# Ordering the scatter-adds of a mixture-of-experts block by expert, with four row buffers

## The chip, the cores and the metric

The kernel runs on one core of one Trainium2 chip. A core has a matrix engine (TensorE, PE in the profile, with its weight loads as PEld), a vector engine (VectorE, DVE), a scalar engine (ScalarE, ACT), a general engine (GpSimd, POOL) that also writes the descriptors of indirect DMAs, an engine that only issues DMAs (SyncE, SP), and 16 DMA engines that move the data of all of them. The metric is the device time of one execution in microseconds (us); less is better.

## What is computed

A perceiver block on `x` (32 x 64 rows of 512 values, 2048 rows in all): cross-attention to a context, causal self-attention, and a feed-forward part with 16 routed experts and a shared one. The change touches only the routed experts. Cut to that, the reference is

```
tidx, tw = _route(x, router_weight, e_bias)          # 4 of 16 experts per row, and their weights
h  = silu(x @ gate_w[e].T) * (x @ up_w[e].T)          # per expert e, 256 wide
yo = h @ down_w[e].T
combine = zeros((T, E)).at[arange(T)[:, None], tidx].add(tw)
routed  = einsum('te,teh->th', combine, yo)
return routed + shared
```

Every row has four different experts, so its result is the sum of the shared part and four scaled rows.

## The kernel before

Attention and the shared expert come first and leave `x` plus the shared part in `out`, tile by tile (16 tiles of 128 rows). Meanwhile the router's choices are sorted into a list of blocks: a block is 128 places of one expert, the blocks of an expert follow each other, the last block of each expert is filled up with dummy rows, and the whole is rounded up to a multiple of four blocks. In the execution profiled there are 76 blocks.

Then the routed part runs block by block, with its work spread over five engines, each in its own program order:

- POOL (`pool_block`, L593) gathers the 128 normalised rows of a block with an indirect DMA (L587) into one of four buffers `xg` (`x_rows`, `XG = 4`), and scatters the 128 result rows of a block with an indirect DMA that adds into `out` (L591). Each DMA needs its list of rows copied beforehand (L584, `idxg` and `idxs`). In its turn for block b it gathers block b + 4, then waits, then scatters block b. As POOL works in order, a gather stands behind the scatter of the block before.
- PE (`pe_block`) does for block b the gate-up product (12 matmuls, into psQ or psR), the down product of block b - 1 (6 matmuls, into psO), the transposes of block b + 2's gathered rows (L1274, into psA) and the transposes of the hidden values (L1408). At the start of a group of blocks it reads a packed word into registers that says which expert each block has.
- ACT applies silu (L729), scales the result rows with their routing weights into `y_rows` (`scale_y`, L810) and copies transposed values; DVE multiplies (L967) and makes the low parts of split values.
- SP loads the next experts' raw weights (1.5 MB each, L482) as soon as one of two buffers is free. At the first block of an expert, ACT and DVE split the weights of the expert two further on into high and low parts (L801, L1238), which frees a buffer and releases a load.

The order of the scatters is kept by two semaphores, one for even and one for odd blocks (`sc_sem(q)`). Before the scatter of block b, POOL waits in

```
pool.wait_ge(sc_sem(1 - q), 16 * ((b + 1) // 2) if type(b) is int else 8 * (b + q))
```

until the scatter of block b - 1 has landed. Two adds in flight on the same row of `out` could lose one; rows of one expert are all different, dummy rows apart, those of two experts need not be. There are two buffers `y_rows`, and ACT waits until the scatter two blocks back has landed before it fills one again.

Of the kernel before, what the change touches and what calls it, by code (L numbers as in the profile page):

```python
# [20 lines left out]
ALU = mybir.AluOpType  # L21
ACT = mybir.ActivationFunctionType
AX = mybir.AxisListType
F32 = mybir.dt.float32
F32R = mybir.dt.float32r
I32 = mybir.dt.int32
P = 128
# [4 lines left out]
def perceiver_block(nc, x, ctx, ctxT, mask, WT, bqkv, rwT, ebias, ew, shw, out):  # L32
    B, TQ, D = x.shape
    TK = mask.shape[1]
    NT = B * TQ // P
# [5 lines left out]
    E = rwT.shape[1]  # L41
# [11 lines left out]
    NB = (NROW * K + E * (P - 1)) // P  # L53
    NB += NB % 2
    NSH = shw.shape[0]

    XG = 4

    CH = 4

# [4 lines left out]
    with ExitStack() as es:  # L65
        def sb(name, shape, dt=F32, stack=es):
            return stack.enter_context(nc.sbuf_tensor(name, shape, dt))
# [14 lines left out]
        acc = sb("acc", [P, NT, D])  # L82
# [82 lines left out]
        psO2 = psum("psO2")  # L165
        phase1.close()

# [21 lines left out]
        end_blk = sb("end_blk", [P, E])  # L192
        iota_b = sb("iota_b", [P, NB])
        block_cmp = sb("block_cmp", [P, NB, E])
        block_expert = sb("block_expert", [P, NB + 1])
        changes = sb("changes", [P, 3, NB])
# [5 lines left out]
        split_at = sb("split_at", [P, NB], I32)  # L202
# [3 lines left out]
        four_bits = sb("four_bits", [P, NB // XG])  # L206
        eight_bits = sb("eight_bits", [P, NB // XG - 1])
        experts_of = sb("experts_of", [P, NB // XG - 1], I32)
        pick = sb("pick", [P, NT, E])
        slot_f = sb("slot_f", [P, K, NT])  # L210
        slot_i = sb("slot_i", [P, NT, K], I32)
# [3 lines left out]
        entry = sb("entry", [P, NT, K, 2], I32)  # L215
        addr_st = [sb(f"addr_st{q}", [P, K], I32) for q in range(2)]
        entry_st = [sb(f"entry_st{q}", [P, K, 2], I32) for q in range(2)]
        y_rows = [sb(f"y_rows{q}", [P, D]) for q in range(2)]
        idxg = [sb(f"idxg{q}", [P, 1], I32) for q in range(XG)]
        idxs = [sb(f"idxs{q}", [P, 1], I32) for q in range(2)]  # L220
        spare = sb("spare", [P, 1])
        list_sb = sb("list_sb", [P, NB, 2], I32)

# [2 lines left out]
        psY = [psO, psO2]  # L226
# [4 lines left out]
        SPLIT_TILES = 4  # L231

        F_ADDR = 39
        F_TABLE = F_ADDR + 20

        SURE = NROW * K // P // XG - 1

# [12 lines left out]
        out_stored = sem("out_stored")  # L250
# [20 lines left out]
        finals_step = sem("finals_step")  # L271
# [74 lines left out]
        y_ready = sem("y_ready")  # L346
        idxg_ready = sem("idxg_ready")
        idxs_ready = sem("idxs_ready")
        xg_loaded = [sem(f"xg_loaded{q}") for q in range(XG)]
        rXT_done = sem("rXT_done")  # L350
        spare_ready = sem("spare_ready")
        scattered0 = sem("scattered0")
        scattered1 = sem("scattered1")
# [140 lines left out]
        def _(pool):  # L494
# [84 lines left out]
            def sc_sem(q):  # L579
                return (scattered0, scattered1)[q]  # L580

            def index(dst, b, done):

                pool.tensor_copy(dst[:], list_sb[:, bass.ds(b, 1), 0]).then_inc(done, 1)  # L584

            def gather(g):
                pool.indirect_dma_start(out=x_rows[g][:], out_offset=None, in_=xn3_dram,  # L587
                                        in_offset=bass.IndirectOffsetOnAxis(ap=idxg[g][:, 0:1], axis=0)).then_inc(xg_loaded[g], 16)

            def scatter(q):  # L590
                pool.indirect_dma_start(out=out, out_offset=bass.IndirectOffsetOnAxis(ap=idxs[q][:, 0:1], axis=0),  # L591
                                        in_=y_rows[q][:], in_offset=None, compute_op=ALU.add).then_inc(sc_sem(q), 16)

            def pool_block(b, m, first=False, more=True, next_index=True):

                q, g, after = m % 2, m % XG, (m + 1) % XG
                if more:

                    pool.wait_ge(idxg_ready, b + XG + 1)
                    pool.wait_ge(rXT_done, b + 1)  # L600
                index(idxs[q], b, idxs_ready)
                if more:
                    gather(g)
                if not first:

                    pool.wait_ge(sc_sem(1 - q), 16 * ((b + 1) // 2) if type(b) is int else 8 * (b + q))
                pool.wait_ge(idxs_ready, b + 1)
                pool.wait_ge(y_ready, b + 1)
                if next_index:

                    pool.wait_ge(xg_loaded[after], 16 * ((b + 1) // XG + 1) if type(b) is int else (16 // XG) * (b + 1 - after) + 16)
                    index(idxg[after], b + XG + 1, idxg_ready)
                elif not first:

                    pool.tensor_tensor(spare[:], zero_row[:, 0:1], zero_row[:, 1:2], ALU.add).then_inc(spare_ready, 1)
                scatter(q)

            pool.wait_ge(list_loaded, 16)
            pool.wait_ge(xn3_stored, 16 * NT)
# [3 lines left out]
            pool.wait_ge(idxg_ready, XG)  # L623
            for g in range(XG):
                gather(g)
            pool.wait_ge(xg_loaded[0], 16)
            index(idxg[0], XG, idxg_ready)

            pool.wait_ge(out_stored, 16 * NT)
            pool_block(0, 0, first=True)  # L630
            def pool_group(k):
                for m in range(XG):
                    pool_block(XG * k + 1 + m, 1 + m)
            last = last_group(pool)
            with pool.Fori(0, SURE - 1) as k:
                pool_group(k)
            with pool.Fori(SURE - 1, NB // XG - 2) as k:
                with pool.If(last - k > 1):
# [1 line left out]

            left = 2 * XG - 1
            for r in range(left):
                pool_block(XG * last + 1 + r - XG, 1 + r, more=r + XG < left, next_index=r + XG + 1 < left)

            for q in range(2):
                pool.wait_ge(sc_sem(q), (16 * XG // 2) * last + 16 * XG // 2)
# [2 lines left out]
        def _(act):  # L649
# [154 lines left out]
            def scale_y(b, q, first):  # L804

                act.wait_ge(rY_done, b + 1)
                if not first:

                    act.wait_ge((scattered0, scattered1)[q], 8 * (b - q))
                act.activation(y_rows[q][:], psY[q][:], ACT.Copy, scale=list_sb[:, bass.ds(b, 1), 1].bitcast(F32)).then_inc(y_ready, 1)  # L810

            def act_block(b, q, more, nxt, first=False, second=False):

                silu_unit(b, q, rGU_done, rsilu_ready, rh_ready, first)
                split_parts(nxt, (0,))
                if not first:
                    scale_y(b - 1, 1 - q, second)
                h_hi(b, rHT_done, rhh_ready)
                if more:
                    rx_hi(b + 2, q)  # L820
                split_parts(nxt, (1, 2, 3))
# [2 lines left out]
            rx_hi(1, 1)  # L824

            act.wait_ge(list_loaded, 16)
            act_block(0, 0, True, 2, first=True)
            for b in (1, 2, 3):
                act_block(b, b % 2, True, act.value_load(split_at[0:1, b:b + 1], min_val=0, max_val=31), second=b < 3)

            def act_two(k):
                three_splits = act.value_load(split_three[0:1, bass.ds(k, 1)], min_val=0, max_val=(1 << 15) - 1)
                for q in range(2):
                    act_block(2 * k + 2 + q, q, True, (three_splits >> 5 * (q + 1)) & 31)
            last = last_group(act)
            with act.Fori(1, SURE * XG // 2) as k:
                act_two(k)
            with act.Fori(SURE * XG // 2, NB // 2 - 2) as k:
                with act.If((XG // 2) * last - k > 0):
# [1 line left out]
            b = XG * last + XG - 2  # L841
# [5 lines left out]
        def _(dve):  # L847
# [45 lines left out]
            tt = dve.tensor_tensor  # L893
# [191 lines left out]
            def step(ins):  # L1085
                count[0] += 1
                ins.then_inc(finals_step, 1)
                dve.wait_ge(finals_step, count[0])
# [66 lines left out]
            def finals_packed():  # L1155


                step(dve.scalar_tensor_tensor(out=two[:], in0=split_f[:, 3:NB:2], scalar=32.0, in1=split_f[:, 2:NB - 1:2], op0=ALU.mult, op1=ALU.add))
                step(dve.scalar_tensor_tensor(out=split_three[:], in0=two[:], scalar=32.0, in1=split_f[:, 1:NB - 2:2], op0=ALU.mult, op1=ALU.add))

                n = NB // XG - 1
                step(dve.memset(four_bits[:, n:n + 1], 0.0))
                step(dve.scalar_tensor_tensor(out=two_bits[:], in0=changes[:, 2, 3:NB - 1:2], scalar=2.0, in1=changes[:, 2, 2:NB - 2:2], op0=ALU.mult, op1=ALU.add))
                step(dve.scalar_tensor_tensor(out=four_bits[:, 0:n], in0=two_bits[:, 1::2], scalar=4.0, in1=two_bits[:, 0::2], op0=ALU.mult, op1=ALU.add))
                step(dve.scalar_tensor_tensor(out=eight_bits[:], in0=four_bits[:, 1:n + 1], scalar=16.0, in1=four_bits[:, 0:n], op0=ALU.mult, op1=ALU.add))
                step(dve.scalar_tensor_tensor(out=experts_of[:], in0=eight_bits[:], scalar=16.0, in1=block_expert[:, 2:2 + XG * (n - 1) + 1:XG], op0=ALU.mult, op1=ALU.add))

                step(dve.tensor_scalar(more_f[:], end_blk[:, E - 1:E], -1.0 - SURE * XG, None, ALU.add))
                step(dve.tensor_copy(more_i[:], more_f[:]))
                step(dve.tensor_scalar(more_groups[:], more_i[:], XG.bit_length() - 1, None, ALU.logical_shift_right))  # L1170
                assert count[0] == F_TABLE, count

            def dve_shared(t, q, more, pieces=None, part=None):
# [85 lines left out]
            last = last_group(dve)  # L1259
# [313 lines left out]
```

## Time and profile before

| | |
|---|---|
| device time, median of 3 runs | 1031.32 us (1029.85 to 1033.64) |
| profiled execution, first to last instruction (span) | 1028.0 us |
| PE busy | 901.4 us, 88% of the span |
| DVE, ACT, POOL busy | 491.8, 356.9, 337.7 us |
| indirect scatters, gathers | 76 and 76 |

The page of the profile describes one execution; its span is 3.3 us shorter than the median of the timed runs. "Idle" times belong to the engine named in a row; what ended the wait is inferred from semaphores. PE's busy time is modelled and includes matmuls at either of its two clocks, so 88% does not say that PE is the bound in every stage.

### The profile page before, as it was taken

The numbers are of one execution on the slowest core, as the hardware profiler recorded it, in microseconds if no ns is written. First come the engines' busy times: TensorE is split into PE (matmuls) and PEld (weight loads), VectorE is DVE, ScalarE is ACT, GpSimd is POOL, SyncE is SP. The second block draws the span as 40 slices with busy tenths as digits, with TensorE's granted clock in tenths as the row PEclk, the third lists the DMA queues.
The fourth block names the chain that finished last, engine by engine and source line by source line (L and its number), as shares of the span: only waits on it lengthen the run. The fifth ranks groups of instructions, "written<-read, shape, count | busy, mean of one in ns | idle before, by whom it ended". The sixth has DMA issues, their size and how long they took to land.

```text
span 1028.0 us, 16898 instructions
## 1 busy us (share of the span) xinstructions
PE 901.4 (88%) x4244; PEld 650.3 (63%) x4245; DVE 491.8 (48%) x1253; ACT 356.9 (35%) x746; POOL 337.7 (33%) x474
## 2 busy tenths in 40 slices
PE   5899999999999977799996987798788897878984
PEld 1456666566666556588884766676676676657763
DVE  2557666676766666833353323522363223332250
ACT  1433333333333242122232333533463334433351
POOL 1000000000000000265663454554544556345552
PEclk8999999999999988999998999999988999899998
DMA  9866665676654604111115555745667455654553
GB/s 343 325 252 259 267 243 204 219 267 259 260 219 184 246 21 174 42 44 59 62 52 197 126 101 137 210 86 98 151 196 197 89 101 128 158 129 96 98 92 46
DMA packets 42196, 165.42 MB, mean 161 GB/s; under 512 B 7872, under 2 KB 8128, under 8 KB 35392
## 3 DMA queue, kind: packets, MB, share of 16 engines
q1 hardware_dynamic: 23104, 125.26, 33.2%
q0 software_dynamic: 19072, 39.93, 20.5%
q8 instruction: 9, 0.15, 0.1%
q14 instruction: 11, 0.09, 0.0%
HBM read 131.98 MB, written 33.18 MB: 161 GB/s over the span
## 4 chain that ended last, share of the span: by engine, by line
DMA 42%; PE 35%; issue 9%; POOL 8%; DVE 3%; POOLq 1%; ACT 1%; SPq 0%; ACTq 0%; DVEq 0%
DMA out_dram<-y_rows,idxs 34%; PE psS L1293 6%; PE psO L1300 5%; PE psQ L1286 5%; PE psO L1286 4%; POOL list_dram L563 4%; PE psR L1286 4%; DMA list_dram<-entry_st,addr_st 3%; PE psA L1274 3%; PE psB L1274 2%; POOL idxg L584 2%; PE psO L1368 2%; PE psS L1353 1%; DMA xg<-xn_dram,idxg 1%; PE psQ L1394 1%
## 5 line engine op out<-in xcount | busy, mean ns | idle before, releaser
L1394 PE MATMUL psQ<-wts,xh 128*128 (+1 forms) x432 | 144.3, 416 | 16.6 <-issue 10.3
L1394 PE MATMUL psR<-wts,xh 128*128 (+1 forms) x432 | 145.1, 418 | 2.7 <-issue 1.4
L512 POOL TENSOR_TENSOR rstd<-veps,minus_half 128x1 f32<-128x1 f32 x48 | 26.3, 549 | 354.9 <-DVE veps L858 354.9
L1394 PE MATMUL psO<-wts,h_hi_T 128*128 (+1 forms) x432 | 133.9, 391 | 4.0 <-DVE h_lo_T L972 4.0
L591 POOL DMA_INDIRECT out_dram<-y_rows,idxs x76 | 122.3, 1609 | 41.6 <-POOL idxg L584 24.7
L972 DVE TENSOR_TENSOR h_lo_T<-psB,h_hi_T 128x256 fp32r<-128x256 f32 x108 | 45.7, 423 | 173.7 <-ACT h_hi_T L734 173.6
L1394 PEld LDWEIGHTS psQ<-wts,xh 128*128 128x128 f32 x432 | 80.9, 197 | 35.5 <-issue 19.9
L1274 PE MATMUL psA<-ident,xg 128*128 128x128 f32 x304 | 51.0, 293 | 58.3 <-DMA xg<-xn_dram,idxg 56.6
L1394 PEld LDWEIGHTS psO<-wts,h_hi_T 128*128 128x128 f32 x432 | 81.4, 189 | 21.9 <-DVE h_lo_T L972 3.1
L1394 PEld LDWEIGHTS psR<-wts,xh 128*128 128x128 f32 x432 | 81.5, 199 | 18.3 <-issue 3.4
L1274 PEld LDWEIGHTS psA<-ident,xg 128*128 128x128 f32 x304 | 35.3, 146 | 83.0 <-issue 72.2
L1394 PE MATMUL psR<-wts,xl 128*128 (+1 forms) x216 | 87.6, 406 | 0.0
L1394 PE MATMUL psQ<-wts,xl 128*128 (+1 forms) x216 | 87.2, 403 | 0.0
L1394 PE MATMUL psO<-wts,h_lo_T 128*128 (+1 forms) x216 | 84.3, 390 | 0.0
L587 POOL DMA_INDIRECT xg<-xn_dram,idxg x76 | 77.6, 1021 | 12.5 <-issue 8.4
L810 ACT ACTIVATE y_rows<-psO,list_sb 128x512 f32<-128x512 f32 x76 | 52.2, 687 | 82.2 <-PE psO L1394 67.5
L584 POOL COPY idxg<-list_sb 128x1 int32 (+1 forms) x76 | 17.0, 226 | 167.5 <-DMA out_dram<-y_rows,idxs 154.9
L563 POOL DMA_INDIRECT list_dram<-entry_st,addr_st x64 | 64.5, 1008 | 21.2 <-issue 21.2
L967 DVE TENSOR_TENSOR hbuf<-sgate,psQ 128x256 f32<-128x256 f32 x54 | 22.7, 421 | 100.2 <-ACT sgate L729 100.0
L734 ACT CAST h_hi_T<-psB 128x256 fp32r<-128x256 f32 x108 | 40.0, 371 | 83.8 <-PE psB L1408 83.6
L1293 PE MATMUL psS<-ctxT_sb,xT 128*64 128x512 f32 x256 | 64.6, 629 | 2.0 <-DMA ctxT_sb<-in_ctxT_dram 2.0
L1300 PE MATMUL psO<-ctx_sb,prob1T 128*64 128x512 f32 x256 | 64.1, 623 | 0.7 <-ACT prob1T L670 0.7
(190 smaller groups left out, 1516.0 us busy)
## 6 DMA issues: line engine op xcount, KB each, us to landing
ctxT_sb<-in_ctxT_dram SPq DMA_DIRECT2D x16, 2048.0 KB, 8.2
ctx_sb<-in_ctx_dram SPq DMA_DIRECT2D x16, 2048.0 KB, 7.8
raw<-in_ew_dram SPq DMA_DIRECT2D x16, 1536.0 KB, 7.1
acc<-in_x_dram SPq DMA_DIRECT2D x16, 256.0 KB, 8.8
mask_sb<-in_mask_dram SPq DMA_DIRECT2D x32, 128.0 KB, 3.0
xn_dram<-xn SPq DMA_DIRECT2D x16, 256.0 KB, 4.5
xT_dram<-xT SPq DMA_DIRECT2D x16, 256.0 KB, 3.4
xraw<-xT_dram SPq DMA_DIRECT2D x16, 256.0 KB, 2.7
```

Source lines behind the costliest of these rows:

```text
L563: pool.indirect_dma_start(out=list_dram, out_offset=bass.IndirectOffsetOnAxis(ap=addr_st[q][:, r:r + 1], axis=0), in_=entry_st[q][:, r, :] ...
L584: pool.tensor_copy(dst[:], list_sb[:, bass.ds(b, 1), 0]).then_inc(done, 1)
L587: pool.indirect_dma_start(out=x_rows[g][:], out_offset=None, in_=xn3_dram, in_offset=bass.IndirectOffsetOnAxis(ap=idxg[g][:, 0:1], axis=0) ...
L591: pool.indirect_dma_start(out=out, out_offset=bass.IndirectOffsetOnAxis(ap=idxs[q][:, 0:1], axis=0), in_=y_rows[q][:], in_offset=None, com ...
L734: act.copy(h_hi_T[:].rearrange("p c n -> p (c n)"), psH[:, 0:I]).then_inc(ready, 1)
L810: act.activation(y_rows[q][:], psY[q][:], ACT.Copy, scale=list_sb[:, bass.ds(b, 1), 1].bitcast(F32)).then_inc(y_ready, 1)
L972: dve.tensor_tensor(h_lo_T[:].rearrange("p c n -> p (c n)"), psH[:, 0:I], h_hi_T[:].rearrange("p c n -> p (c n)").bitcast(F32), ALU.subtra ...
L1274: last = pe.transpose(ps[:, c * P:(c + 1) * P], src[:, c * P:(c + 1) * P], ident[:])
L1286: last = pe.matmul(ps[:], a[:, c], w[:, n, c], start=(k == 0 and c == 0), stop=(k == 2 and c == DC - 1))
L1293: last = pe.matmul(psS[h * TQ:(h + 1) * TQ, :], xT1[:, c, h * TQ:(h + 1) * TQ], ctxT_sb[:, h, c], start=(c == 0), stop=(c == DC - 1))
L1300: last = pe.matmul(psO[h * TQ:(h + 1) * TQ, :], prob1T[:, kc, h * TQ:(h + 1) * TQ], ctx_sb[:, h, kc], start=(kc == 0), stop=(kc == KC - 1))
L1394: ins = pe.matmul(ps[:], a[:, c], w(c), start=first and k == 0, stop=last and k == 3 * chunks - 1)
```

## The change

Scatters of blocks of the same expert no longer wait for each other, except for the one two blocks back, which shares the semaphore. Before the scatter of block b, POOL now waits until scatter b - 2 has landed; for scatter b - 1 it waits only where block b is the first of its expert, or an empty block behind the last expert. Whether that is so comes from a table of bits, `new_four`, one word for four blocks, which DVE makes with five more small steps and POOL reads into a register at each group. The rows scaled by ACT go to four places instead of two, and these lie in the first four tiles of `acc`, the accumulator whose content has by then been stored to `out`; ACT therefore waits for these stores (`out_stored`) before it begins the blocks. The list of rows `idxs` has four buffers too. A constant `AHEAD = XG` is brought in for the distance of the gathers, which stays four blocks. The first loop turn of POOL and of ACT is written out.

```
+    YR = 4
...
+        y_rows = acc[:, 0:YR]
...
-        y_rows = [sb(f"y_rows{q}", [P, D]) for q in range(2)]
-        idxs = [sb(f"idxs{q}", [P, 1], I32) for q in range(2)]
+        idxs = [sb(f"idxs{q}", [P, 1], I32) for q in range(YR)]
...
-        F_TABLE = F_ADDR + 20
+        F_TABLE = F_ADDR + 25
...
+            AHEAD = XG
+            def pool_block(b, m, new=None, more=True, next_index=True):
+                q, g, ahead, after = m % 2, m % XG, (m + AHEAD) % XG, (m + AHEAD + 1) % XG
+                static = type(b) is int
...
+                    pool.wait_ge(idxg_ready, b + AHEAD + 1)
+                    pool.wait_ge(rXT_done, b + AHEAD - XG + 1)
+                index(idxs[g], b, idxs_ready)
                 if more:
-                    gather(g)
-                if not first:
-                    pool.wait_ge(sc_sem(1 - q), 16 * ((b + 1) // 2) if type(b) is int else 8 * (b + q))
+                    gather(ahead)
+                if not (static and b < 2):
+                    pool.wait_ge(sc_sem(q), 16 * (b // 2) if static else 8 * (b - q))
+                if not (static and b == 0):
+                    pool.wait_ge(sc_sem(1 - q), 16 * ((b + 1) // 2) if new is None else 8 * (b + q) - 16 + new * 16)
                 pool.wait_ge(idxs_ready, b + 1)
                 pool.wait_ge(y_ready, b + 1)
...
             def pool_group(k):
+                word = new_word(k)
                 for m in range(XG):
-                    pool_block(XG * k + 1 + m, 1 + m)
+                    pool_block(XG * k + 1 + m, 1 + m, new_bit(word, m))
...
-                    act.wait_ge((scattered0, scattered1)[q], 8 * (b - q))
-                act.activation(y_rows[q][:], psY[q][:], ACT.Copy, ...)
+                    act.wait_ge((scattered0, scattered1)[q], 8 * (b - YR - q) + 16)
+                slot = b % YR if type(b) is int else b & (YR - 1)
+                act.activation(y_rows.rearrange("p r d -> p (r d)")[:, bass.ds(slot * D, D)], psY[q][:], ACT.Copy, ...)
...
+            act.wait_ge(out_stored, 16 * NT)
             act_block(0, 0, True, 2, first=True)
...
+                step(dve.memset(new_expert[:, NB:NB + 1], 0.0))
+                step(dve.tensor_scalar(past_end[:], iota_b[:], end_blk[:, E - 1:E], None, ALU.is_ge))
+                step(tt(new_expert[:, 0:NB], changes[:, 2], past_end[:], ALU.max))
+                step(dve.scalar_tensor_tensor(out=new_two[:], in0=new_expert[:, 2::2], scalar=2.0, in1=new_expert[:, 1::2], op0=ALU.mult, op1=ALU.add))
+                step(dve.scalar_tensor_tensor(out=new_four[:], in0=new_two[:, 1::2], scalar=4.0, in1=new_two[:, 0::2], op0=ALU.mult, op1=ALU.add))
```

Two places in the program show how the order on an engine changes. The first is POOL's loop over groups of four blocks, from its first odd block on. Before, a block's turn reads:

```order
L600 REGISTER_ALU [waits idxg_ready]
L584 ISA [waits rXT_done]
L584 COPY idxs1<-list_sb 128x1
L587 DMA xg1<-xn3_dram,idxg1 128x512
L606 REGISTER_ALU
L611 ISA [waits y_ready,idxs_ready,scattered0]
L584 ISA [waits xg_loaded2]
L584 COPY idxg2<-list_sb 128x1
L591 DMA out_0_dram<-y_rows1,idxs1 2176x512
```

In the changed kernel the same turn has the load of the word once per group, a second wait on a scatter semaphore and register work around it (`scattered1` is that of the block's own parity, two blocks back; `scattered0` is that of the other):

```order
L654 TENSOR_LOAD new_four
L654 ISA x2
L610 REGISTER_ALU
L611 REGISTER_ALU [waits idxg_ready]
L591 ISA [waits rXT_done]
L591 COPY idxs1<-list_sb 128x1
L594 DMA xg1<-xn3_dram,idxg1 128x512
L617 REGISTER_ALU
L620 ISA [waits scattered1]
L620 REGISTER_ALU
L626 ISA [waits y_ready,idxs_ready,scattered0]
L598 DMA out_0_dram<-acc,idxs1 2176x512
```

The gather stands where it stood, ahead of the waits of its turn and behind the scatter of the turn before; only the value waited for on `scattered0` and the wait on `scattered1` differ. The second place is ACT's start of the routed part. Before:

```order
L787 CAST xh1<-psA 128x512 [waits rXT_done]
L729 ACTIVATE sgate<-psQ 128x256 [waits rGU_done,list_loaded]
L801 CAST wts<-raw 128x768 [waits raw_loaded]
L734 CAST h_hi_T<-psB 128x256 [waits rHT_done]
L787 CAST xh0<-psA 128x512 [waits rXT_done]
```

And in the changed kernel:

```order
L821 CAST xh1<-psA 128x512 [waits rXT_done]
L763 ACTIVATE sgate<-psQ 128x256 [waits rGU_done,out_stored,list_loaded]
L835 CAST wts<-raw 128x768 [waits raw_loaded]
L768 CAST h_hi_T<-psB 128x256 [waits rHT_done]
L821 CAST xh0<-psA 128x512 [waits rXT_done]
```

The first silu of the routed part now also waits for the stores of `out`, on which before only POOL waited. PE's instructions are the same in both kernels.

## Rows read from the trace of the kernel before

**Rows 1.** The page: shares of the chain that ended last, and the scatters' group.

```profile
DMA 42%; PE 35%; issue 9%; POOL 8%; DVE 3%; POOLq 1%; ACT 1%; SPq 0%; ACTq 0%; DVEq 0%
...
L591 POOL DMA_INDIRECT out_dram<-y_rows,idxs x76 | 122.3, 1609 | 41.6 <-POOL idxg L584 24.7
```

**Rows 2.** Stages: from:to, us, busy PE, PEld, DVE, ACT, POOL, PEclk, DMA share, GB/s.

```profile
569.00:1009.00 440.00, 373.57 (x1748) 296.81 (x1748) 156.93 (x270) 176.06 (x343) 224.31 (x289) 0.97 0.57 129
...
632.00:645.00 13.00, 8.21 (x36) 6.48 (x35) 1.74 (x4) 3.44 (x7) 4.84 (x7) 0.87 0.58 155
```

**Rows 3.** The chain, 800 to 830: start us, us, what.

```profile
815.43 4.58 DMA out_dram<-y_rows,idxs
...
820.97 4.50 DMA out_dram<-y_rows,idxs
```

**Rows 4.** Waits, 569 to 1009: total us, times, longest.

```profile
POOL idxg L584 <- DMA out_dram<-y_rows,idxs: 154.9, 69, 6.2
```

**Rows 5.** Timeline, a block without waits on PE: start us, us, instruction.

```profile
676.78 0.70 PE L1394 MATMUL psQ<-wts,xh 128*128 x2
...
680.98 0.60 PE L1274 MATMUL psA<-ident,xg 128*128 128x128 f32 x4
...
681.38 0.69 ACT L810 ACTIVATE y_rows<-psO,list_sb 128x512 f32<-128x512 f32 x1 [1.10 <-PE psO L1394]
...
681.55 0.71 PE L1394 MATMUL psR<-wts,xh 128*128 x2
```

**Rows 6.** Timeline, PE at a group's start.

```profile
955.59 0.65 PE L1274 MATMUL psA<-ident,xg 128*128 128x128 f32 x4 [0.50 <-DMA xg<-xn_dram,idxg]
...
957.78 0.72 PE L1394 MATMUL psQ<-wts,xh 128*128 x2 [1.32 <-issue]
```

**Rows 7.** Timeline, the first scatter, and the gather behind it.

```profile
567.20 0.69 ACT L810 ACTIVATE y_rows<-psO,list_sb 128x512 f32<-128x512 f32 x1 [0.98 <-PE psO L1394]
...
568.74 1.63 POOL L591 DMA_INDIRECT out_dram<-y_rows,idxs  x1 [0.28 <-issue]
...
570.73 1.00 POOL L587 DMA_INDIRECT xg<-xn_dram,idxg  x1 [0.16 <-issue]
```

**Rows 8.** All gathers (L587), issue to landing.

```profile
DMA to landing us min/median/max: 3.3/4.0/8.0
```

**Rows 9.** All scatters (L591), issue to landing.

```profile
DMA to landing us min/median/max: 4.3/4.6/9.6
```

**Rows 10.** Timeline, PE: first and last gate-up of 74 blocks.

```profile
569.01 0.74 PE L1394 MATMUL psQ<-wts,xh 128*128 x2 [1.20 <-DVE wts L1238]
...
1009.02 0.72 PE L1394 MATMUL psR<-wts,xh 128*128 x2 [0.67 <-issue]
```

**Rows 11.** DMA issues, 569 to 1009: KB each, median us to landing.

```profile
raw<-in_ew_dram SPq DMA_DIRECT2D x11, 1536.0 KB, 7.1
```

**Rows 12.** Timeline around the load of one expert's raw weights.

```profile
617.51 0.70 PE L1394 MATMUL psR<-wts,xh 128*128 x2
...
628.99 0.33 SPq L482 DMA_DIRECT2D raw<-in_ew_dram  x1
...
629.88 1.00 POOL L587 DMA_INDIRECT xg<-xn_dram,idxg  x1 [0.16 <-issue]
...
637.47 0.78 PE L1274 MATMUL psA<-ident,xg 128*128 128x128 f32 x4 [4.79 <-DMA xg<-xn_dram,idxg]
```

**Rows 13.** Timeline, the start: SP's last store, ACT's first silu.

```profile
551.66 0.42 SPq L469 DMA_DIRECT2D out_dram<-acc  x1
...
560.71 0.38 ACT L729 ACTIVATE sgate<-psQ 128x256 f32<-128x256 f32 x1 [3.63 <-PE psQ L1394]
```

**Rows 14.** All stores of `acc` (L469) and of zeros, issue to landing.

```profile
DMA to landing us min/median/max: 2.0/2.0/9.4
```

**Rows 15.** Timeline, DVE: a table step, and the wait behind the last.

```profile
439.55 0.19 DVE L1166 SCALAR_TENSOR_TENSOR experts_of<-eight_bits,block_expert 128x19 int32<-128x19 f32 x1
...
442.05 0.42 DVE L967 TENSOR_TENSOR hbuf<-sgate,psQ 128x256 f32<-128x256 f32 x1 [1.75 <-ACT sgate L729]
```

More of the change, by code:

```diff
@@ L208, in perceiver_block @@
         experts_of = sb("experts_of", [P, NB // XG - 1], I32)
+        new_expert = sb("new_expert", [P, NB + 1])
+        past_end = sb("past_end", [P, NB])
+        new_two = sb("new_two", [P, NB // 2])
+        new_four = sb("new_four", [P, NB // XG], I32)
         pick = sb("pick", [P, NT, E])
@@ L588, in gather, with scatter @@
                                         in_offset=bass.IndirectOffsetOnAxis(ap=idxg[g][:, 0:1], axis=0)).then_inc(xg_loaded[g], 16)
[L590 to L596, printed above, removed]
+            def scatter(q, g):
+                pool.indirect_dma_start(out=out, out_offset=bass.IndirectOffsetOnAxis(ap=idxs[g][:, 0:1], axis=0),
+                                        in_=y_rows[:, g], in_offset=None, compute_op=ALU.add).then_inc(sc_sem(q), 16)
+            AHEAD = XG
+            def pool_block(b, m, new=None, more=True, next_index=True):
+                q, g, ahead, after = m % 2, m % XG, (m + AHEAD) % XG, (m + AHEAD + 1) % XG
+                static = type(b) is int
                 if more:
-                    pool.wait_ge(idxg_ready, b + XG + 1)
-                    pool.wait_ge(rXT_done, b + 1)
-                index(idxs[q], b, idxs_ready)
+                    pool.wait_ge(idxg_ready, b + AHEAD + 1)
+                    pool.wait_ge(rXT_done, b + AHEAD - XG + 1)
+                index(idxs[g], b, idxs_ready)
                 if more:
-                    gather(g)
-                if not first:
-                    pool.wait_ge(sc_sem(1 - q), 16 * ((b + 1) // 2) if type(b) is int else 8 * (b + q))
+                    gather(ahead)
[3 more added lines that the diff above has]
+                    pool.wait_ge(sc_sem(1 - q), 16 * ((b + 1) // 2) if new is None else 8 * (b + q) - 16 + new * 16)
                 pool.wait_ge(idxs_ready, b + 1)
@@ L609, in pool_block @@
                 if next_index:
-                    pool.wait_ge(xg_loaded[after], 16 * ((b + 1) // XG + 1) if type(b) is int else (16 // XG) * (b + 1 - after) + 16)
-                    index(idxg[after], b + XG + 1, idxg_ready)
-                elif not first:
+                    at = b + AHEAD + 1 - XG
+                    pool.wait_ge(xg_loaded[after], 16 * (at // XG + 1) if static else (16 // XG) * (at - after) + 16)
+                    index(idxg[after], b + AHEAD + 1, idxg_ready)
+                elif not (static and b == 0):
                     pool.tensor_tensor(spare[:], zero_row[:, 0:1], zero_row[:, 1:2], ALU.add).then_inc(spare_ready, 1)
-                scatter(q)
+                scatter(q, g)
             pool.wait_ge(list_loaded, 16)
@@ L625, in _, with new_word, new_bit @@
                 gather(g)
-            pool.wait_ge(xg_loaded[0], 16)
-            index(idxg[0], XG, idxg_ready)
-            pool.wait_ge(out_stored, 16 * NT)
-            pool_block(0, 0, first=True)
+            for g in range(AHEAD + 1 - XG):
+                pool.wait_ge(xg_loaded[g], 16)
+                index(idxg[g], g + XG, idxg_ready)
+                if g + XG < AHEAD:
+                    pool.wait_ge(idxg_ready, g + XG + 1)
+                    pool.wait_ge(rXT_done, g + 1)
+                    gather(g)
+            pool.wait_ge(out_stored, 16 * NT)
+            pool.wait_ge(finals_step, F_TABLE)
+            def new_word(k):
+                return pool.value_load(new_four[0:1, bass.ds(k, 1)], min_val=0, max_val=15)
+            def new_bit(word, m):
+                return (word >> m) & 1
+            pool_block(0, 0)
+            for m in range(XG):
+                pool_block(1 + m, 1 + m)
             def pool_group(k):
+                word = new_word(k)
                 for m in range(XG):
-                    pool_block(XG * k + 1 + m, 1 + m)
+                    pool_block(XG * k + 1 + m, 1 + m, new_bit(word, m))
             last = last_group(pool)
-            with pool.Fori(0, SURE - 1) as k:
+            with pool.Fori(1, SURE - 1) as k:
                 pool_group(k)
@@ L642, in _ @@
             for r in range(left):
-                pool_block(XG * last + 1 + r - XG, 1 + r, more=r + XG < left, next_index=r + XG + 1 < left)
+                if r % XG == 0:
+                    word = new_word(last - 1 + r // XG)
+                pool_block(XG * last + 1 + r - XG, 1 + r, new_bit(word, r % XG), more=r + AHEAD < left, next_index=r + AHEAD + 1 < left)
             for q in range(2):
@@ L807, in scale_y @@
                 if not first:
-                    act.wait_ge((scattered0, scattered1)[q], 8 * (b - q))
-                act.activation(y_rows[q][:], psY[q][:], ACT.Copy, scale=list_sb[:, bass.ds(b, 1), 1].bitcast(F32)).then_inc(y_ready, 1)
+                    act.wait_ge((scattered0, scattered1)[q], 8 * (b - YR - q) + 16)
+                slot = b % YR if type(b) is int else b & (YR - 1)
+                act.activation(y_rows.rearrange("p r d -> p (r d)")[:, bass.ds(slot * D, D)], psY[q][:], ACT.Copy, scale=list_sb[:, bass.ds(b, 1), 1].bitcast(F32)).then_inc(y_ready, 1)
             def act_block(b, q, more, nxt, first=False, second=False):
@@ L826, in _, with act_two @@
             act.wait_ge(list_loaded, 16)
+            act.wait_ge(out_stored, 16 * NT)
             act_block(0, 0, True, 2, first=True)
             for b in (1, 2, 3):
-                act_block(b, b % 2, True, act.value_load(split_at[0:1, b:b + 1], min_val=0, max_val=31), second=b < 3)
-            def act_two(k):
+                act_block(b, b % 2, True, act.value_load(split_at[0:1, b:b + 1], min_val=0, max_val=31), second=True)
+            def act_two(k, second=False):
                 three_splits = act.value_load(split_three[0:1, bass.ds(k, 1)], min_val=0, max_val=(1 << 15) - 1)
                 for q in range(2):
-                    act_block(2 * k + 2 + q, q, True, (three_splits >> 5 * (q + 1)) & 31)
+                    act_block(2 * k + 2 + q, q, True, (three_splits >> 5 * (q + 1)) & 31, second=second and q == 0)
             last = last_group(act)
-            with act.Fori(1, SURE * XG // 2) as k:
+            act_two(1, True)
+            with act.Fori(2, SURE * XG // 2) as k:
                 act_two(k)
```

## The prediction

> **What bounds the kernel now.** I read the page's chain first: 42% of it is DMA, and the scatters of the routed blocks are its largest group, 76 of them [rows 1]. The stages come next: from the gate-up of the third block to that of the last the kernel spends 440.0 us, 73 blocks at 6.03 us each [rows 2, 10]. In that stage the chain is a row of scatters: one goes out, lands 4.5 us later, POOL copies a list and issues the next, 5.54 us after the one before in the pair shown [rows 3]. POOL stood 154.9 us waiting for a scatter's landing, 69 times [rows 4]. So here the landing of the scatter before ends last, not PE.
>
> What PE needs by itself is read from a block on which it never waited: gate-up to gate-up 4.77 us (676.78 to 681.55) [rows 5]. The order of POOL couples the two: the gather of a block stands behind a scatter, so a late scatter makes a late gather, and PE then waits for its rows.
>
> **What the change moves, priced.** Call T the start of a block's gate-up, P the time from one to the next, and b the block whose result is scattered.
>
> *The scatter's wait.* For a block of the expert of the block before, the wait falls back to scatter b - 2. At P = 4.8 that one went out 9.6 us earlier and has landed (median 4.6 [rows 9]), so it costs nothing. What is late next is the scaled row itself, then the gather behind the scatter. The scaled row of the block before is ready 5.3 us after T (676.78 to 681.38 + 0.69) [rows 5]; its scatter follows 0.85 us after that (567.89 to 568.74) and the next gather 1.99 us later (to 570.73) [rows 7]; it lands 4.0 us on [rows 8]. That is T(b+1) + 12.1 for the rows of block b + 5, which PE transposes 4.2 us into block b + 3 [rows 5], at T(b+1) + 2P + 4.2 = 13.7. There are 1.6 us to spare, so PE sets the pace. If gathers set it, the loop is T(b+1) to the gate-up of block b + 4, 0.57 us behind the transposes [rows 5], so 3P = 8.1 + L + 0.6 with L the time to landing: P = 4.2 at L = 4.0, 4.8 at L = 5.6, and 6.03 as now at L = 9.4.
>
> *First blocks of an expert.* They still wait for scatter b - 1. The full wait costs 5.54 us per scatter [rows 3] against 4.77 on PE, 0.8 us late, once for each change of expert (15 among 76 blocks at least). The spare 1.6 us cover one; two or three one-block experts in a row use it up. I price them at nothing alone and put what remains into the next term.
>
> *Loads of raw weights.* Twelve run in the stage, 11 issued inside it and one just ahead, 7.1 us each [rows 11]. One went out 11.5 us after the gate-up of the block in which its split began (617.51 to 628.99). A gather issued 0.9 us into it kept PE waiting 4.79 us, until 637.47, 8.5 us after the load went out [rows 12]: the gather ended about with the load. In the changed kernel the load leaves at T + 11.5 and the gather behind that first block's scatter at T + 4.8 + 8.1 = 12.9, again inside it. By the row it is through at T + 11.5 + 8.5 = 20.0; PE wants it at T + 4.8 + 13.7 = 18.5. A lone load thus costs 1.5 us. Where several small experts follow each other, a scatter caught in a load holds the next expert's first scatter too, and the cost doubles. I take 2.0 us for each of 12, 24 us. Bounds: nothing, if the gathers slip past; and 4.1 us each, 49 us, if the gather takes the longest 8.0 us [rows 8] (12.9 + 8.0 - 18.5 = 2.4) and PE's clock falls in the wait. Around the wait of 4.79 us the granted clock was 0.87 over 13 us [rows 2], that is 3.4 us at 1.2 GHz in place of 2.4, which loses 1.7.
>
> Here the Trainium skill speaks otherwise: "DMA: Bandwidth & Descriptors", section on queues, rings and completion order, says that each DMA engine takes packets in turn from the queues that have work. By that a small gather would not have to sit out a load of another queue, and this term would be near nothing. The row above differs: the gather sat it out.
>
> *PE at group starts.* After the transposes, PE begins the next block's gate-up 0.57 us later when nothing intervenes [rows 5], but 2.19 us later where it reads a word into registers [rows 6]: 1.6 us. It does so every eight blocks up to the 58th, then every four, and once at the tail: 11 times, 18 us. Unchanged, but it now stands on the path.
>
> *POOL's own work.* From what releases it to the scatter POOL takes 1.0 us (landing at 820.01, scatter at 820.97) [rows 3], from there to the gather 1.99, for the gather 1.00 [rows 7]: 4.0 us a block. So 0.8 us a block is free for two or three register steps and a wait; what goes beyond that lengthens the block. The word per four blocks: a like load (of the count of groups) stands between the scatter and the gather of [rows 7], whose 1.99 us are no longer than elsewhere, so I take nothing. Laid open as on PE it would be 1.6 us in four blocks, which the spare 1.6 us still hold. Below nothing it can't be.
>
> *Start.* ACT's first silu, at 560.71, now waits for the last store: issued 551.66, landing 9.4 us later at 561.1 [rows 13, 14]. 0.4 us late, on the path: all of PE's second block follows. Bounds 0 and 1.
>
> *Table.* Five DVE steps at 0.2 us [rows 15], 1.0 us, lie in DVE's wait of 1.75 us behind the table [rows 15]. Nothing; 1 us if that cover is gone.
>
> *Four row buffers, ACT's slot arithmetic.* ACT need no longer wait for a landing; scaling takes the same 0.69 us. The gain is already in P. *The end* behind the last gate-up I leave as it is: several experts end there and the last scatters still wait for each other. At best it wins one scatter's wait, some 3 us.
>
> **The sum.** 73 blocks at 4.77 are 348; with 18 for PE's loads 366, with 24 for the raw weights 390. Against 440 that is 50 less; 0.4 is given back at the start. The profiled 1028 us become 978. The median of the timed runs stands 3.3 us above the profiled span, so 1031.3 becomes about 981.
>
> **Rivals.**
> - *The loads cost PE nothing* (the stage is 366): 24 us better, about 957. For it: 1.6 us of slack, and PE's own halts at group starts give the gathers time. Against: rows 12. It is what the skill's turn-taking, named above, would give. 0.12.
> - *Gathers set the pace.* With scatters no longer strung out, a gather may stand behind two of them and take some 7 us instead of 4.0. Then P = (8.7 + 7)/3 = 5.2: 73 x 5.2 = 382, and with the raw loads 24 and a part of PE's halts hidden, say 10, 416: about 1008. For it: one queue serves both, and gathers reach 8.0 [rows 8]. Against: at P = 4.8 a scatter lands 4.6 us after it went out, so two hardly overlap, and the gather comes 1.99 us behind a scatter just as it does now. 0.14.
> - *Nothing changes:* the bits say "new" nearly everywhere. Then every scatter waits as now: 1031 + 0.4, about 1032. I read the packing as right (bit m of word k is block 4k + 1 + m). 0.05.
> - *Slower:* gathers later than 9.4 us on average, the point found above. If each were caught as long as the slowest scatter, 9.6 [rows 9], P = 6.1, 445 + 10 for the halts against 440: about 1045. That needs two overlapping scatters to slow each other so much that every gather does worse than the worst seen. 0.05.
>
> **Numbers.** My forecast case, 968 to 996 us, has 0.64. The range for 8 in 10 takes in the rival below and the upper bound of the raw loads (25 more, 1006): 957 to 1007. Half a per cent of the time, 5 us, is about what a measurement here can tell from no change. Faster by more: the forecast, the first two rivals, 0.90. Same: 0.05. Slower: 0.05.
>
> **What the profile after would show.** In 569 to the last gate-up: about 390 us; POOL's wait for scatter landings down from 154.9 to some 30 us, met only at changes of expert; blocks inside a long expert at 4.8 us from gate-up to gate-up; gathers still at about 4.0 us median; PE waiting for gathers only around raw loads; granted clock 0.98 or more. I would be wrong if gathers land at 6 us or later inside long experts, if POOL's turn is longer than 4.8 us, or if PE waits for weights, since loads now have less time between experts: that would show as waits of ACT or PE for `raw` or `wts`.

## The result and the profile after

The changed kernel takes 980.17 us (median of 4 runs, 971.77 to 982.45) against 1032.48 us for the kernel before (4 runs with the three shown above). The ratio on record is 0.943, with a 95% interval of 0.939 to 0.948: 5.7% faster. The two medians by themselves give 0.949, and 0.945 against the fourth run of the kernel before alone (1037.52 us); the repeat below, beside 13 runs of the kernel before, gives 0.941. The forecast was 981, the range 957 to 1007. The profiled execution took 980.09 us, its span is 978.4 us.

Where the time went is seen in the stages. Views of the changed kernel have other line numbers: scatters are L598, gathers L594, the scaling is L845, the copies of row lists L591, the first silu L763, the transposes of gathered rows L1317. First the stretches from the third gate-up to the last (which answers to the long row in [rows 2]), and from the first gate-up to the third; columns as there:

```profile
571.00:959.00 388.00, 357.11 (x1748) 291.82 (x1748) 156.18 (x270) 172.03 (x342) 224.46 (x289) 1.00 0.66 146
...
555.40:570.90 15.50, 12.61 (x44) 9.61 (x42) 6.68 (x11) 6.64 (x12) 1.80 (x4) 0.74 0.26 88
```

By the gate-ups themselves the stage is 388.3 us (570.94 to 959.20) where it was 440.0 [rows 10], 51.7 less. Behind the last gate-up lie 19.2 us, before 19.0. The first stretch grew from 12.9 to 15.6 us; that gives part of the gain back. The granted clock in the stage rose from 0.97 to 1.00, and the same PE work took 357 us of busy time in place of 374. PE's longest wait for a gather was 5.4 us in this stage before and is 2.3 us now. So some 15 us of the gain, an estimate from the modelled busy times, come from work that PE now does at the higher clock.

The chain, over a stretch inside a long expert, is the plainest sign. Before it was one scatter after the other [rows 3]; after, from 800 to 830 (start us, us, what):

```profile
803.71 2.75 PE psQ L1437 x12
806.46 1.36 PE psO L1437 x6
807.82 0.44 PE psA L1317 x4
808.26 0.22 PE psB L1451 x2
808.48 2.75 PE psR L1437 x12
...
822.56 0.22 PE psB L1451 x2
822.78 1.07 issue
823.85 3.01 PE psQ L1437 x12
```

A block is gate-up, down, two sets of transposes, 4.77 us in all, and the next begins. The only gap is PE's halt at the start of a group of blocks. The waits of the stage (total us, times, longest), to set beside [rows 4]:

```profile
POOL idxg L591 <- ACT acc L845: 57.3, 41, 4.8
POOL idxg L591 <- DMA out_dram<-acc,idxs: 41.0, 20, 4.8
...
PE psA L1317 <- DMA xg<-xn_dram,idxg: 15.3, 13, 2.3
```

POOL waits for a landing 20 times instead of 69, and most often for the scaled row, as it should when PE leads. The timeline of one block shows the path of a result and of a gather (start us, us, instruction):

```profile
803.47 0.70 PE L1437 MATMUL psQ<-wts,xh 128*128 x2
...
808.21 0.69 ACT L845 ACTIVATE acc<-psO,list_sb 128x512 f32 x1 [1.25 <-PE psO L1437]
808.24 0.70 PE L1437 MATMUL psR<-wts,xh 128*128 x2
...
809.98 1.59 POOL L598 DMA_INDIRECT out_dram<-acc,idxs  x1 [0.56 <-POOL idxg L591]
...
811.92 1.00 POOL L594 DMA_INDIRECT xg<-xn_dram,idxg  x1 [0.15 <-issue]
...
817.20 0.60 PE L1317 MATMUL psA<-ident,xg 128*128 128x128 f32 x4
```

From the gate-up at 803.47 the row is scaled 5.4 us later (808.90), the scatter goes 1.08 us after that, the gather 1.94 us after the scatter. Issue to landing, of all gathers and of all scatters (beside [rows 8, 9]):

```profile
DMA to landing us min/median/max: 3.3/4.1/8.7
```

```profile
DMA to landing us min/median/max: 4.4/4.8/8.2
```

With 4.1 us the gather lands at 816.0, and PE takes it up at 817.2. There are 1.2 us to spare, not the 1.6 of the prediction.

### The profile page after: what moved, and what is told of

It is laid out like the page before. It is cut to its first block and busy times, and to the rows that moved or that the text cites. A ratio compares the mean times of both kernels' runs of the same rounds, so it can differ in the third digit from the quotient of the medians.

```text
span 978.4 us, 17280 instructions
## 1 busy us (share of the span) xinstructions
PE 884.8 (90%) x4244; PEld 645.5 (66%) x4245; DVE 492.2 (50%) x1258; ACT 353.2 (36%) x746; POOL 338.1 (35%) x475
## 5 line engine op out<-in xcount | busy, mean ns | idle before, releaser
L1437 PE MATMUL psQ<-wts,xh 128*128 (+1 forms) x432 | 141.6, 409 | 15.7 <-issue 8.7
L1437 PE MATMUL psR<-wts,xh 128*128 (+1 forms) x432 | 143.0, 413 | 3.4 <-DVE wts L1281 1.9
L598 POOL DMA_INDIRECT out_dram<-acc,idxs x76 | 120.8, 1589 | 42.2 <-POOL idxg L591 21.9
L1437 PEld LDWEIGHTS psR<-wts,xh 128*128 128x128 f32 x432 | 79.9, 195 | 19.2 <-issue 4.7
L594 POOL DMA_INDIRECT xg<-xn_dram,idxg x76 | 77.0, 1013 | 13.3 <-issue 12.6
L845 ACT ACTIVATE acc<-psO,list_sb 128x512 f32 (+1 forms) x76 | 52.3, 688 | 80.7 <-PE psO L1437 74.1
L1317 PE MATMUL psA<-ident,xg 128*128 128x128 f32 x304 | 47.4, 279 | 22.7 <-DMA xg<-xn_dram,idxg 21.1
L591 POOL COPY idxs<-list_sb 128x1 int32 (+1 forms) x76 | 60.9, 801 | 9.0 <-DMA out_dram<-acc 8.9
L1317 PEld LDWEIGHTS psA<-ident,xg 128*128 128x128 f32 x304 | 37.2, 142 | 37.2 <-issue 22.7
L763 ACT ACTIVATE sgate<-psQ 128x256 f32<-128x256 f32 x54 | 20.9, 387 | 109.5 <-PE psQ L1437 104.8
```

Of the source, the lines that this page charges most:

```text
L845: act.activation(y_rows.rearrange("p r d -> p (r d)")[:, bass.ds(slot * D, D)], psY[q][:], ACT.Copy, scale=list_sb[:, bass.ds(b, 1), 1].bi ...
L1317: last = pe.transpose(ps[:, c * P:(c + 1) * P], src[:, c * P:(c + 1) * P], ident[:])
L1437: ins = pe.matmul(ps[:], a[:, c], w(c), start=first and k == 0, stop=last and k == 3 * chunks - 1)
```

## Experiments

Eight kernels ran in two sets, each on one chip, on which the kernel before took 1038.53 us (rows three to six of the table) and 1040.41 us (the last four). So ratios to the kernel before are compared, as they are on record; they differ by up to 0.002 from the quotients of the medians. For parts, the stage from the third gate-up to the last is compared in each profile. The stage is that of a single execution: two profiles of the changed kernel differ by 1.9 us.

| kernel | us | ratio to before, 95% interval | stage, us |
|---|---|---|---|
| before (above) | 1032.48 | 1 | 440.0 |
| changed (above) | 980.17 | 0.943 (0.939 to 0.948) | 388.3 |
| full wait put back | 1043.33 | 1.004 (1.000 to 1.007) | 453.6 |
| two row buffers | 977.41 | 0.941 (0.935 to 0.947) | 391.4 |
| short loads of raw weights | 959.44 | 0.924 (0.918 to 0.929) | 374.8 |
| gathers five blocks ahead | 965.09 | 0.927 (0.919 to 0.935) | 371.5 |
| changed, once more | 979.06 | 0.941 (0.936 to 0.946) | 390.2 |
| gathers six blocks ahead | 959.90 | 0.924 (0.919 to 0.928) | 371.7 |
| full wait, gathers five ahead | 1037.94 | 0.998 (0.994 to 1.001) | 448.9 |
| five ahead, stores before loads | 962.53 | 0.924 (0.919 to 0.930) | 376.0 |

**Is it the wait?** Theory: scatters that wait for the one before were the bound, and all of the gain is in letting them go. Rival: the two more row buffers gave a part. The first kernel puts the wait back and keeps the rest:

```
-  pool.wait_ge(sc_sem(1 - q), 16 * ((b + 1) // 2) if new is None else 8 * (b + q) - 16 + new * 16)
+  pool.wait_ge(sc_sem(1 - q), 16 * ((b + 1) // 2) if static else 8 * (b + q))
```

> The changed kernel with the full wait put back: every scatter waits for the landing of the one before; four row buffers, the first silu's wait and the loads of the bits stay. Theory (the wait for scatter b - 1 was the bound and its removal is the whole gain): back to scatters about 5.5 us apart or more, 1031 to 1036 us, ratio to before 1.00. Rival (the two more row buffers gave a part, since ACT stood 13.6 us waiting for a buffer to come free in the kernel before): 1005 to 1022 us, ratio 0.975 to 0.99.

Measured: 1043.33 us, ratio 1.004. The gain is gone whole; the number of us lies above the expected one, mostly because the kernel before, too, is slower on this chip. The waits of its stage are those of before again:

```profile
POOL idxg L591 <- DMA out_dram<-acc,idxs: 101.6, 40, 6.1
...
POOL idxg L591 <- issue: 61.5, 28, 5.4
PE psA L1317 <- DMA xg<-xn_dram,idxg: 58.4, 46, 6.1
```

(For the second row the view names no releaser; it counts waits of the same copy, and they end 0.1 to 0.3 us after the landing of the scatter before, as those of the first row do.) The second kernel is the reverse, the order by expert with two buffers:

```
-    YR = 4
+    YR = 2
...
-                                        in_=y_rows[:, g], in_offset=None, compute_op=ALU.add).then_inc(sc_sem(q), 16)
+                                        in_=y_rows[:, q], in_offset=None, compute_op=ALU.add).then_inc(sc_sem(q), 16)
...
```

> The changed kernel with two row buffers in place of four; the scatters wait by expert as changed. ACT then scales block b only when scatter b - 2 has landed. Theory (buffers don't matter): at 4.77 us a block that landing comes about 3 us before the scaling wants it and about level with it in a load of raw weights, so 978 to 986 us. Rival (the buffers are needed once scatters go out as rows get ready): ACT waits again, silu and the copies stand behind it, 990 to 1005 us.

Measured: 977.41 us, ratio 0.941. Two buffers do as well as four. With two, ACT waits for a landing only 6.0 us in all, with four 4.5:

```profile
ACT acc L845 <- DMA out_dram<-acc,idxs: 6.0, 6, 1.5
```

So the rival falls on both sides: the buffers give nothing that can be measured, and the wait is the gain.

**What do the loads of raw weights cost?** The prediction put 24 us on them. This kernel shortens the loads for experts 2 to 15, which then compute with what the buffer held:

```
-                sp.dma_start(raw[:, e % 2], ew[e]).then_inc(raw_loaded, 16)
+                sp.dma_start(raw[:, e % 2, 0:64], ew[e][:, 0:64]).then_inc(raw_loaded, 16)
```

> The changed kernel with the raw weights of experts 2 to 15 loaded for 64 of 3072 columns only, so these experts use what the buffers held before: 12 loads of 7 us in the routed stage become short ones, and all other work stays. Theory (the loads delay gathers, which makes PE wait): the prediction's price of 24 us would give 956 us; the waits of PE for gathers in the trace of the changed kernel, 15.3 us of which 13.4 lie at loads, give 963 to 967 us. Rival (gathers come late by their own length, loads or not): 975 to 980 us.

Measured: 959.44 us, a ratio 0.017 to 0.019 below the changed kernel. Its stage is 13.5 us shorter than that of the changed kernel (15.4 against the second profile of it), and PE's waits for gathers are nearly gone:

```profile
PE psA L1317 <- DMA xg<-xn_dram,idxg: 2.0, 5, 0.6
```

In us it came out 4 below what I expected from the waits; the shortening of the stage is near the 13.4 us that I expected. The rest lies ahead of the third gate-up, where this profile is 9 us earlier (561.65 against 570.94); the shortened loads there are only a part of that, as the kernels of this table differ ahead of the first gate-up by up to 9 us (548.8 to 558.0) where their programs are the same or nearly so.

**Do gathers miss by little?** If the loads hurt only because a gather has 1.2 us to spare, more lead should do what taking the loads away does. One constant gives it, with the same four gather buffers:

```
-            AHEAD = XG
+            AHEAD = XG + 1
```

> The changed kernel with AHEAD = XG + 1: in its turn for block b POOL gathers block b + 5, one turn earlier than before, with the same four buffers. Theory (a gather has about 1 us to spare at 4.77 us a block, and PE's waits of 15.3 us come from gathers that loads make late): the spare time grows to nearly 6 us, PE's waits for gathers go, and the time is 961 to 967 us. Rival (the DMA engines are what is short in a load, so waits move to the scatters or PE waits elsewhere): 974 to 981 us.

Measured: 965.09 us, ratio 0.927, in the expected place. The stage is 371.5 us, less even than with short loads. Loads still run, and DMA engines are as busy (0.69 of the stage), but PE waits for gathers 0.6 us in all:

```profile
PE psA L1317 <- DMA xg<-xn_dram,idxg: 0.6, 1, 0.6
```

So the DMA engines are not what is short in a load. Gathers slow down in it as before, and one block more of lead covers that. The landing of all gathers:

```profile
DMA to landing us min/median/max: 3.3/4.2/8.7
```

One more still:

```
-            AHEAD = XG
+            AHEAD = XG + 2
```

> The changed kernel with AHEAD = XG + 2: the gather of block b + 6 in the turn of block b. With AHEAD = XG + 1 PE waited for gathers 0.6 us in all in the blocks. Theory (that lead was enough): no better than with one turn more, ratio to before 0.922 to 0.933. Rival (the waits in the cluster of small experts, where the scatters queue up, are still those of late gathers): 3 to 6 us less, ratio 0.918 to 0.923.

Measured: 959.90 us, ratio 0.924, a stage of 371.7 us. The theory holds by the stage, which is equal; the intervals of the two ratios overlap. The changed kernel itself, in the same set:

> The changed kernel as it is, once more, beside the next three on one chip, so that they can be set against it. Theory and rivals alike: a ratio to the kernel before of 0.940 to 0.948.

Measured: 979.06 us, ratio 0.941, within what was expected.

**Was it the scatter or the late gather?** Since a gather stands behind a scatter on POOL, the old bound could also have been the gather. The next kernel keeps the full wait and gives the gathers the lead (both edits above together):

> Every scatter waits for the one before, as in the kernel before, but the gathers go one turn earlier (AHEAD = XG + 1). Theory (scatters 5.5 us apart are the bound, and the late gathers only carry it to PE): PE waits less for gathers and more for the row buffers or for nothing it can use, and the end of the scatters does not move by more than what the loads cost twice: ratio to before 0.985 to 1.005. Rival (the late gathers were the bound, and the wait for the scatter mattered only because gathers stood behind it): 0.93 to 0.96.

Measured: 1037.94 us, ratio 0.998. Against the kernel before, lead alone gives nothing that can be told from noise. Against the full wait without lead (1.004, on the other chip) it gives 0.6 points, with intervals that overlap, and a stage 4.7 us shorter. Once the scatters are free it gives 1.4 to 1.7 points. So the late gather was not the bound. One part of my expectation was wrong: I thought PE would wait less for gathers. It waits nearly as long, 53.5 us against 58.4:

```profile
POOL idxg L591 <- DMA out_dram<-acc,idxs: 85.6, 35, 5.2
...
PE psA L1317 <- DMA xg<-xn_dram,idxg: 53.5, 38, 5.6
```

My reading, not tested further: PE runs one block further ahead and then meets the same pace, a gather per scatter.

**The start.** In the changed kernel the first silu waited for a store that stands behind a raw load in SP's order. This kernel, with gathers five ahead, puts the last two stores first:

```
+                sp_shared(t, t % 2, False)
                 load_next_expert(t - NT + 4)
-                sp_shared(t, t % 2, False)
```

> AHEAD = XG + 1, and SP issues the last two stores of out ahead of the two raw loads that stood before them, so that ACT's first silu of the routed part need not wait for a store that comes behind a load. Theory (that wait cost the changed kernel 2.7 us between the first and the third gate-up in its profile, and about nothing in the others): 0 to 3 us less than with AHEAD = XG + 1 alone, ratio 0.922 to 0.929. Rival (the raw loads that now go out later come too late for the first splits): 2 to 5 us more.

Measured: 962.53 us, ratio 0.924. That is inconclusive: the interval covers no change against gathers five ahead (0.927), and its stage is 4.5 us longer while the stretch from the first to the third gate-up is 13.3 us against 13.1. What the late store costs is too little, or too rare, to be shown this way.

The kernels with gathers five or six blocks ahead beat both kernels of this study, at 0.924 to 0.927.

## Why the prediction was right, and where its terms were off

**What bounded the kernel, and what does now.** Right. The full wait put back brings back the time, and after the change the chain inside a long expert runs through PE. POOL's wait for landings fell less than forecast, to 41.0 us and not some 30.

**The price of a free block, 4.77 us.** Right: blocks inside long experts take 4.77 us from gate-up to gate-up (803.47 to 808.24), and 73 of them make the 348 us of the sum.

**The spare time of a gather.** Put at 1.6 us, measured 1.2. The scatter follows the scaled row by 1.08 us and not 0.85, which I had read from the first scatter alone.

**First blocks of an expert.** Next to no cost alone, as forecast: with the loads shortened, all of PE's waits for gathers come to 2.0 us. But I overlooked that the first blocks are written out without their bits: `new` is None there, so the scatters of blocks 1 to 4 still wait in full, though they are of one expert. They go out 5.4 to 5.7 us apart in the changed kernel, and PE waits for three gathers in consequence (0.59, 0.32 and 0.94 us):

```profile
578.78 1.59 POOL L598 DMA_INDIRECT out_dram<-acc,idxs  x1 [0.16 <-issue]
...
584.21 1.60 POOL L598 DMA_INDIRECT out_dram<-acc,idxs  x1 [0.55 <-issue]
...
589.84 1.58 POOL L598 DMA_INDIRECT out_dram<-acc,idxs  x1 [0.55 <-issue]
...
595.49 1.59 POOL L598 DMA_INDIRECT out_dram<-acc,idxs  x1 [0.55 <-issue]
...
599.18 1.59 POOL L598 DMA_INDIRECT out_dram<-acc,idxs  x1 [0.16 <-POOL idxg L591]
```

**Loads of raw weights, 24 us.** The mechanism is right, the size is not: the kernel with short loads has a stage 13.5 to 15.4 us shorter, and the changed kernel's waits for gathers at loads add up to 13.5. Twelve at 2.0 us should have been twelve at some 1.2. One load, the gather behind it and PE's wait, in the changed kernel:

```profile
835.14 0.33 SPq L489 DMA_DIRECT2D raw<-in_ew_dram  x1
...
838.05 1.00 POOL L594 DMA_INDIRECT xg<-xn_dram,idxg  x1 [0.16 <-issue]
...
845.05 0.65 PE L1317 MATMUL psA<-ident,xg 128*128 128x128 f32 x4 [2.32 <-DMA xg<-xn_dram,idxg]
```

Issue to landing of that load, and of that gather:

```profile
DMA to landing us min/median/max: 8.1/8.1/8.1
```

```profile
DMA to landing us min/median/max: 6.9/6.9/6.9
```

The load ended at 843.2 and the gather, issued 2.9 us into it, at 844.9. The Trainium skill ("DMA: Bandwidth & Descriptors", queues, rings and completion order: a DMA engine takes packets in turn from the queues that have work) would have made this term near nothing, as I worked it out. The trace differs: at every one of the twelve loads a gather was issued 2.1 to 4.7 us into it, and the first of each landed 1.6 to 3.1 us behind the load's own landing. Gathers issued outside loads took at most 4.6 us, these 4.3 to 7.6. So the gather sat out the load each time, as I had priced it. What failed is the cost that I drew from it: PE waited at ten of the twelve, 0.7 to 2.3 us. Of my 2.0, 1.5 was the price of a load alone and the rest was for loads that follow each other closely, where I let the cost double. At the five between 724 and 760 us, PE waited 1.4, 0, 1.2, 1.1 and 1.6 us. At the second of them it had stood 1.2 us for split weights, in which the gather caught up.

**PE's halts at group starts, 18 us.** Too large: at a halt without another wait the step from gate-up to gate-up is 6.08 us (817.77 to 823.85) against 4.77, 1.3 us and not 1.6. Ten of them and 2.2 us at the tail make 15. The trace of the kernel before has the smaller step as well: from the transposes to the gate-up 1.91 us at 812.24, where I took the 2.19 of [rows 6].

**What I left out.** I named PE's wait for split weights only among what could go wrong. Away from group starts it came once in the stage, at a block whose expert follows two short ones; the kernel before has the same wait, 1.27 us at 996.45:

```profile
944.61 0.44 PE L1451 MATMUL psB<-ident,hbuf 128*128 128x128 f32 x2
946.98 0.72 PE L1437 MATMUL psR<-wts,xh 128*128 x2 [1.93 <-DVE wts L1281]
```

At two group starts (740.21 and 867.61) the weights came last as well, 0.1 to 0.3 us behind the halt of 1.1. Most blocks in which ACT and DVE split the greater part of an expert's weights also take some 0.25 us longer (5.0 us from gate-up to gate-up). So the 390 us of the sum met 388.3 because terms too large by some 12 us (loads and halts) stood against some 10 us that it did not have: the scatters at the start, the splits, the one wait for weights, and a fall of the clock, below. Added up from their rows these four come to some 9 us, an estimate; the rest is not accounted for. That the sum met the stage within 2 us is thus luck in part, and so is the hit of the total: in us the forecast missed by 1, but as a ratio it was 981/1031.3 = 0.951 where 0.943 is on record.

**Start, 0.4 us.** Too small. ACT did wait for the store:

```profile
561.05 0.38 ACT L763 ACTIVATE sgate<-psQ 128x256 f32<-128x256 f32 x1 [4.71 <-DMA out_dram<-acc]
```

The stretch from the first to the third gate-up took 15.6 us in place of 12.9. In the second profile of the same kernel it took 13.5, with full wait 12.4, so it is 0 to 2.7 us, where I had put the upper bound at 1. The longest of them is the one in which the clock fell once more, below.

**The two kinds of time.** The changed kernel's median lies 1.8 us above the profiled span, not 3.3. That, too, is within the spread of the runs.

**The rivals.** That gathers set the pace is refuted: their landing stayed at 4.1 us median. That loads cost PE nothing is refuted by 14 us. No change and slower did not come.

## What to carry to other kernels

When transfers must keep an order, ask which pairs really conflict, and wait for those alone; a chain of landings is priced by its pitch (5.5 us here) against what the engine behind it needs (4.8 us). Then look at what stands in program order behind the released instruction: a gather with 1.2 us to spare turns each slow transfer into a wait, and one block more of lead, without more memory, took another 16.8 us off the stage (388.3 to 371.5, in profiles of two sets). The same lead was worth at most 0.6 points of ratio while the chain was there, so a tuning step that failed is worth another try once the bound has moved.

## What the runs showed of the hardware

Three things were not expected. A small gather sat out a large load of another queue, at each of twelve loads; the part on the raw weights above has the numbers.

The granted clock fell to 1.2 GHz after short waits of PE, but not after each. From the second gate-up to the third it was 0.78 in the changed kernel against 1.00 before. Ahead of that PE had waited 1.01 us for what follows ACT's late silu, and then 0.73 us; in the kernel before, 0.55 and 0.73. Inside the stage it fell behind a wait of 1.87 us at 661.73, but not behind the longer one of 2.32 us at 845.05. The stretches behind these two waits, columns as in [rows 2]:

```profile
662.36:668.76 6.40, 6.40 (x27) 5.18 (x26) 1.54 (x3) 1.27 (x4) 2.45 (x3) 0.73 0.57 123
845.68:850.50 4.82, 4.82 (x28) 4.01 (x26) 3.56 (x6) 3.39 (x7) 2.80 (x3) 1.00 0.56 83
```

The length of a wait alone does not decide it; what does is not settled by these runs.

And the scatters landed later in the changed kernel, 4.8 us in the median against 4.6. Of the 75 pairs of neighbours 30 overlapped between issue and landing, half of these by less than 0.4 us. But that is not shown to be the reason: with the full wait put back, where no two are in flight together, the median is 4.8 as well:

```profile
DMA to landing us min/median/max: 4.5/4.8/9.3
```

With the loads shortened it is also 4.8 (the longest 5.5), so the loads are not the reason either. Differences between chips and the new place of the scaled rows remain, among others, and no run tells them apart.
